# Loads as contiguous blocks, own columns on the cells' queue, and another order of the side work in a two-layer graph kernel

### What is the reference?

```python
# x: (4096, 128), adj: (4096, 4096) symmetric support, all float32
def layer0(h, adj, weight, bias):
    a = adj + eye(4096)
    d = rsqrt(sum(a, axis=1))
    return (d[:, None] * a * d[None, :]) @ (h @ weight) + bias

def layer1(z, dist, W, B):
    sens = exp(-(1.0 / dist - 1.0) ** 2 / (2.0 * 0.5 * 0.5))
    return where(dist < 1.0, sens, 0.0) @ (z @ W + B)

h = relu(layernorm(x)); x = x + layer0(h, adj, L0_gnn_weight, L0_gnn_bias)
h = relu(layernorm(x)); x = x + layer1(h, adj, L1_gnn_W, L1_gnn_B)
```

### What was edited?

The cells now lie in DRAM in the order of the loads, so that a load of several cells is one block in which a partition's cells follow each other; where the slots are neighbours too, source and target are single runs of up to 8 KB per partition. The planner adds a cost to slots that aren't neighbours, counts a load that waits up to 0.024 us as ready at once, and has other times for the engines. SyncE issues the own columns, between the cells, in place of ScalarE. The place of the degree sums among the products is set for each step; own products and edge work have other steps.

```diff
-AGAIN = {11: 5, 12: 4, 13: 8, STEPS: STEPS, STEPS + 1: STEPS}
-OWN_LOAD = [8, 9, 9, 10, 10, 11, 12, 13]
-OWN_PRODUCT = [max(s, min(2 * p + 2, STEPS)) for p, s in enumerate(OWN_LOAD)]
-EDGE_TILES = {9: 4, 10: 6, 11: 6, 12: 4, 13: 4, 15: 6, 16: 2}
+AGAIN = {11: 5, 12: 5, 13: 8, STEPS: STEPS, STEPS + 1: STEPS}
+OWN_LOAD = [7, 8, 9, 10, 10, 11, 12, 13]
+EDGE_TILES = {9: 6, 10: 2, 12: 6, 13: 6, 15: 2, 16: 2, 17: 2, 18: 4, 19: 2}
 EDGES_FROM = min(EDGE_TILES)
-DEGREE_AT = 4
-OWN_AT = 3
+DEGREE_AT = [3, 3, 4, 5, 3, 4, 3, 5, 4, 5, 5, 5, 4, 4]
+OWN_AT = 1
+OWN_LATE = 0
+COLUMN_FIRST = ()
...
-CELL_TIME, PRODUCT_TIME, SUM_TIME, DEGREE_TIME, SCALE_TIME = 0.73, 2.0, 0.7, 2.0, 5.0
-DMA_START, PE_START, TOKENS_END = 8.0, 35.0, 30.0
-APART = 20
+OWN_PRODUCT = [max(s + OWN_LATE, min(2 * p + 2, STEPS)) for p, s in enumerate(OWN_LOAD)]
+CELL_TIME, PRODUCT_TIME, SUM_TIME, DEGREE_TIME, SCALE_TIME = 0.839, 2.0, 0.7, 1.7, 4.974
+DMA_START, PE_START, TOKENS_END = 8.0, 37.45, 21.083
+APART = 14.703
+SPREAD, AT_ONCE = 0.795, 0.024
...
-            if j == (DEGREE_AT if s + 1 < STEPS else OTHER - 1):
+            if j == (DEGREE_AT[s] if s + 1 < STEPS else OTHER - 1):
...
-                cost = (wait, spare, max((holder[x] if holder[x] is not None else -1) for x in slots), stride, a)
+                apart_cost = SPREAD * len(cells) if stride > 1 and len(cells) > 1 else 0
+                cost = (wait + apart_cost, wait, spare, max((holder[x] if holder[x] is not None else -1) for x in slots), stride, a)
...
-            count = next((m for m, x in options.items() if x[0][0] == 0), max(options))
+            count = next((m for m, x in options.items() if x[0][0] <= AT_ONCE), max(options))
...
+        own_behind = {s: max([rows[s][-1]] + columns[s - 1][-1:], key=number.get) for s in set(OWN_LOAD)}
...
-                src = adj_d[r, g:g + count] if load.kind == "row" else adj_d[r:r + count, g]
+                src = adj_d[firsts[turn] * P * CELL:firsts[turn + 1] * P * CELL].rearrange("(p c e) -> p c e", p=P, e=CELL)
+                dst = cells_of(load).rearrange("p c a w -> p c (a w)")
+                if len(load.slots) > 1 and load.slots[1] - load.slots[0] == 1:
+                    src = src.rearrange("p c e -> p (c e)")
+                    dst = flat[:, load.slots[0] * CELL:(load.slots[-1] + 1) * CELL]
...
-                sp.dma_start(cells_of(load).rearrange("p c a w -> p c (a w)"), src.rearrange("c p e -> p c e")).then_inc(signal, 16)
+                sp.dma_start(dst, src).then_inc(signal, 16)
+                for p in range(PIECES):
+                    if load is own_behind[OWN_LOAD[p]]:
+                        wait_slots(sp, range(p * OWN_SLOTS // PIECES, (p + 1) * OWN_SLOTS // PIECES))
+                        sp.dma_start(own[:, p * PIECE_K:(p + 1) * PIECE_K], own_d[p].rearrange("p (k i) -> p k i", i=OWN))\
+                          .then_inc(own_in[p], 16)
...
-            def load_own(p):
-                wait_slots(act, range(p * OWN_SLOTS // PIECES, (p + 1) * OWN_SLOTS // PIECES))
-                act.dma_start(own[:, p * PIECE_K:(p + 1) * PIECE_K], own_d[p].rearrange("p (k i) -> p k i", i=OWN))\
-                   .then_inc(own_in[p], 16)
...
-                for p in range(PIECES):
-                    if OWN_LOAD[p] == s:
-                        load_own(p)
```

More of the change, by code:

```diff
@@ L19 @@
 from contextlib import ExitStack
+from itertools import accumulate
 CORES = 8
@@ L91, in order_of_loads @@
         if s + 1 < STEPS:
-            loads += groups("row", s + 1, s, PAIRS)
-            loads += groups("column", s, s + 2, STEPS)
+            row, column = groups("row", s + 1, s, PAIRS), groups("column", s, s + 2, STEPS)
+            loads += column + row if s in COLUMN_FIRST else row + column
         if s + 2 in AGAIN and s + 2 < STEPS:
@@ L243, in place @@
             loads.append(part)
-            clock["dma"] += cost[0] + CELL_TIME * count
+            clock["dma"] += cost[1] + CELL_TIME * count
             if load.kind != "again":
@@ L260, in graph_layers @@
     nc = bass.Bass("TRN2", target_bir_lowering=False)
-    adj_d = nc.dram_tensor("adj_cells", [STEPS, PAIRS, P, CELL], f32, kind="ExternalInput").ap()
     own_d = nc.dram_tensor("adj_own", [PIECES, P, PIECE_K * OWN], f32, kind="ExternalInput").ap()
@@ L271, in graph_layers @@
     loads, work, slot_of, free_after, last_load = place()
+    firsts = list(accumulate([len(x.cells) for x in loads], initial=0))
+    adj_d = nc.dram_tensor("adj_cells", [firsts[-1] * P * CELL], f32, kind="ExternalInput").ap()
     summable = [x for x in loads if x.kind in ("row", "column")]
@@ L388, in _ @@
                 sp.dma_start(xt[j], xt_d[j]).then_inc(xt_in[j], 16)
-            for load in loads:
+            for turn, load in enumerate(loads):
                 if load.over >= 0:
@@ L395, in _ @@
                     sp.wait_ge(centred, SLABS)
-                r, g = load.cells[0]
-                count = len(load.cells)
-                src = adj_d[r, g:g + count] if load.kind == "row" else adj_d[r:r + count, g]
+                src = adj_d[firsts[turn] * P * CELL:firsts[turn + 1] * P * CELL].rearrange("(p c e) -> p c e", p=P, e=CELL)
[3 more added lines that the diff above has]
+                    dst = flat[:, load.slots[0] * CELL:(load.slots[-1] + 1) * CELL]
                 if load.kind == "again":
@@ L933 @@
     nc = graph_layers()
+    loads = place()[0]
     x, adj = np.asarray(x), np.asarray(adj)
@@ L939 @@
         xs = rolled(x, first, 0)
-        cells = a[:N - OWN].reshape(STEPS, W, PAIRS, STEP_T, P).transpose(0, 2, 4, 3, 1)
+        cells = a[:N - OWN].reshape(STEPS, W, PAIRS, STEP_T, P).transpose(0, 2, 4, 3, 1).reshape(STEPS, PAIRS, P, CELL)
         own = a[N - OWN:].reshape(OWN, PIECES, PIECE_K, P).transpose(1, 3, 2, 0)
         maps.append({
-            "adj_cells": np.ascontiguousarray(cells).reshape(STEPS, PAIRS, P, CELL),
+            "adj_cells": np.concatenate([np.stack([cells[cell] for cell in x.cells], axis=1).reshape(-1) for x in loads]),
             "adj_own": np.ascontiguousarray(own).reshape(PIECES, P, PIECE_K * OWN),
```

### Where does the old version spend its time?

How to read it: one execution, slowest core, us unless ns; L and a number is a source line. 1 busy time by engine, 2 the same in 40 slices (tenths; PEclk the granted TensorE clock), 3 DMA queues, 4 the chain that set the end, 5 groups by cost and what they waited for, 6 DMA issues and landing times.

```text
span 400.0 us, 4656 instructions; the slowest of 8 cores (390.8 to 400.0 us)
## 1 busy us (share of the span) xinstructions
PE 338.8 (85%) x1172; PEld 204.9 (51%) x1172; DVE 241.2 (60%) x361; ACT 157.2 (39%) x359; POOL 16.3 (4%) x20
## 2 busy tenths in 40 slices
PE   4992692886978799997999789979989968999996
PEld 2881340442446377663644537746544546656552
DVE  0379538768586879787766369858443854512330
ACT  3243030020312303330302806999799899512200
POOL 1000000000000000000000000000130530100000
PEclk9997597796989899999999969989998995999999
DMA  7999999999999999999284999199750210000000
GB/s 198 301 320 283 280 323 278 331 295 306 280 313 273 332 295 322 293 322 325 92 224 128 305 321 329 48 308 327 251 224 0 54 52 2 28 0 2 0 1 26
DMA packets 40377, 83.92 MB, mean 210 GB/s; under 512 B 2208, under 2 KB 2720, under 8 KB 39328
## 3 DMA queue, kind: packets, MB, share of 16 engines
q1 hardware_dynamic: 38192, 74.19, 59.7%
q10 hardware_dynamic: 2160, 9.44, 7.6%
HBM read 83.36 MB, written 0.26 MB: 209 GB/s over the span
## 4 chain that ended last, share of the span: by engine, by line
PE 31%; DMA 25%; SPq 21%; ACT 11%; issue 7%; DVE 4%; ACTq 1%; DVEq 0%
SPq L406 20%; DMA store<-adj_cells 17%; DMA store<-adj_own 8%; PE bank L558 7%; PE bank L503 7%; PE bank L484 6%; PE bank L489 3%; ACT store L635 2%; PE bank L549 2%; ACT store L632 2%; PE bank L535 2%; PE bank L541 2%; PE bank L529 1%; ACT dstep L609 1%; DVE col_sum L802 1%
## 5 line engine op out<-in xcount | busy, mean ns | idle before, releaser
L484 PE MATMUL bank<-store,support 128*128 128x512 f32 x272 | 136.3, 645 | 28.5 <-DMA store<-adj_cells 25.6
L484 PEld LDWEIGHTS bank<-store,support 128*128 128x128 f32 x272 | 54.8, 207 | 87.9 <-issue 86.8
L489 PE MATMUL bank<-store,support 128*128 128x256 f32 x352 | 85.4, 390 | 5.2 <-ACT support L621 5.2
L489 PEld LDWEIGHTS bank<-store,support 128*128 128x128 f32 x352 | 68.0, 196 | 25.6 <-issue 17.7
L758 DVE TENSOR_TENSOR row_part<-row_part,store 128x1024 f32<-128x1024 f32 x42 | 51.5, 1225 | 21.8 <-DMA store<-adj_cells 19.1
L595 ACT ACTIVATE degree<-bank 128x2 f32<-128x2 f32 (+1 forms) x15 | 2.5, 168 | 156.1 <-PE bank L466 156.1
L503 PE MATMUL bank<-store,support 128*128 128x512 f32 x64 | 35.0, 700 | 10.0 <-DMA store<-adj_own 7.5
L834 DVE TENSOR_TENSOR own_sum<-own_sum,store 128x512 f32<-128x512 f32 x30 | 21.8, 726 | 14.7 <-DMA store<-adj_own 12.2
L503 PEld LDWEIGHTS bank<-store,support 128*128 128x128 f32 x64 | 13.8, 225 | 29.7 <-issue 29.6
L558 PE MATMUL bank<-store 128*128 128x512 f32 x64 | 28.5, 592 | 0.0
L714 POOL TENSOR_TENSOR store<-store,bias 128x512 f32<-128x512 f32 x8 | 15.0, 1881 | 328.9 <-DMA store<-x_tiles 328.9
(11 more groups left out here) (75 smaller groups left out, 297.3 us busy)
## 6 DMA issues: line engine op xcount, KB each, us to landing
store<-adj_cells SPq DMA_DIRECT2D x31, 1024.0 KB, 18.2
store<-adj_cells SPq DMA_DIRECT2D x35, 512.0 KB, 13.6
store<-adj_cells SPq DMA_DIRECT2D x16, 768.0 KB, 15.7
store<-adj_own ACTq DMA_DIRECT2D x8, 1024.0 KB, 8.9
store<-adj_cells SPq DMA_DIRECT2D x27, 256.0 KB, 13.6
store<-x_turned SPq DMA_DIRECT2D x8, 256.0 KB, 6.2
store<-x_tiles SPq DMA_DIRECT2D x5, 256.0 KB, 2.6
store<-x_tiles ACTq DMA_DIRECT2D x3, 256.0 KB, 8.6
```

The source lines that it names most:

```text
L484: last = pe.matmul(bank[j][:, :].rearrange("p (h w) -> p h w", w=W), support[:, k, :], cut, start=first, stop=False, skip_group_check=True)
L489: last = pe.matmul(bank[j][:, half], support[:, k, :], store[:, slot, a, :], start=first and n == 0, stop=False, skip_group_check=True)
```

### How fast was the old version?

| what | before |
|---|---|
| time, median of 3 runs | 402.65 us (401.39 to 402.96) |
| profiled execution: its time, span of its slowest core | 401.57 us, 400.0 us |
| busy: PE, DVE, ACT | 338.8, 241.2, 157.2 us |
| loads of cells | 31 of 1024 KB, 16 of 768, 35 of 512, 27 of 256 |
| bytes moved, mean rate | 83.92 MB, 210 GB/s |

### What did the forecast say?

It took loads to bound the kernel until about 180 us, then TensorE with gaps. Gains of 8, 5 and 3 us less 2 us given back made 402.65 - 14 = about 388 us, 8 times in 10 between 376 and 401.

### What happened to the run time?

New time over old: 0.9327, so faster.

The kernel after takes 375.02 us (median, 373.14 to 378.53) beside 402.8 us before on the same chip: ratio 0.9327, 95% interval 0.9253 to 0.9401, so 27.8 us less. The profiled execution has a span of 371.5 us on its slowest core, against 400.0.

A forecast was written before the change was run, and what follows sets the result against it.

The forecast's parts named there:

- bound by loads until about 180 us: Until about 180 us loads set the pace: from 60 to 80 us DMA 0.99 busy at 304 GB/s, TensorE working 10.60 us.
- longer pieces: In the 180 us bound by loads, contiguous loads up to 8 KB per partition save 5 to 11 us; 8 us taken.
- The bound: Loose limit on the loads' speedup, from 220 to 240 us: 313 GB/s at share 1.00 against 304 at 0.99.
- edge work that now meets the tail: At the end of the kernel, edge work moved from crowded steps 9 to 13 costs 2 us.
- a less crowded ScalarE: TensorE's waits for ScalarE's scaled support, 2.9 + 5.2 + 2.1 us before, shrink by 3 us.
- fewer waits of the queue of cells: Later, where TensorE bounds, the cells' queue stands still less for product slots (31.2 + 17.8 us before): 5 us gained.
- The forecast's risk: Own columns in the one queue hold up cells behind them: eight holds of 1.5 to 2 us, about 409 us; slower 0.12.
- The sum: Over the whole kernel: 8 us from loads, 5 from the queue, 3 from ScalarE, less 2 for edge work: 14 us.

### Why the forecast had the right side but half the gain

The forecast was 388 us, between 376 and 401; its terms add up to 14 us less than before. The kernel takes 375.0, 27.8 us less, just below the range. The runs part the gain, each kernel with one part more than the one ahead of it: the layout with neighbouring slots took 389.7 us (13.1 less); with the planner's times, the places of the degree sums and the repeated cell 390.7 (nothing, within the noise); with the own columns in the queue of the cells, at their new steps and places, 382.8 (8.0 less); with the edge work in its new steps 375.0 (7.8 less). The order of the parts matters, as shown below, and the other parts without the new layout were not run.

**The main cause, with just under half of the gain, is the rate of the loads, and it was mis-sized.** The forecast said that the kernel is bound by loads until about 180 us and that longer pieces move 3 to 6% faster, 5 to 11 us, of which it took 8. That the loads bind and would move faster was right; how much, and by what, was not. The rate from 40 to 140 us went from 301 to 336 GB/s, 12%, and the degree sum of step 7 came 16.3 us earlier, 162.6 to 146.3. The bound came from one stretch of the trace before, 313 GB/s, in which loads with 8 KB pieces ran beside cells in 2 KB pieces; a mixture bounds the pure case only from below. Two runs part the rate. The kernel before with contiguous blocks in 2 KB pieces moved 316 GB/s on its slowest core and 318 to 323 on the others, and took 396.8 us; the kernel after with its pieces cut to 2 KB moved 320 and took 384.3. So contiguous blocks in DRAM gave about half, and pieces of up to 8 KB, with the order inside a block that they need, the other half. The forecast priced only the second. The first half came from the column loads (several cells of one column of the grid), whose cells lay 4 MB apart, while those of a row load already lay side by side. Before, the 2 KB packets of column loads took 115 ns and those of row loads 102; with contiguous blocks both took 102. The 13.1 us of the layout with neighbouring slots alone are nearly the whole forecast from this one part.

**The edge work's cost in the tail had the wrong sign.** The forecast gave back 2 us for edge work that now meets the tail, and took 3 for a less crowded ScalarE. The waits for ScalarE's scaled support did not fall (10.2 and 10.0 us). But the tail after the last degree sum shrank from 105.6 to 98.2 us, and with the edge work alone back in its old steps it was 105.9 and the kernel took 382.8 us: 7.8 us. Before, six tiles due at step 15 kept ScalarE busy ahead of the copies that TensorE needs, a single wait of 5.5 us; spread as two to four tiles over each of the later steps, twelve tiles fit between the copies better than eight did, with 1.8 us of such waits. TensorE's granted clock gained with it: of the tail's 7.4 us, 3.3 are idle time of TensorE and 4.1 its busy time, at a clock of 0.99 against 0.94.

**The queue's standstills fell in the forecast and rose on the chip.** The forecast took 5 us from fewer waits of the queue of cells. These waits for products grew from 49.0 to 52.4 us, and SyncE waited longer for sums and newly for the own columns' slots. Yet the kernel is faster, so their length does not price the gain. The middle of the kernel did become 4.8 us shorter, as if the term had held, but for another reason. TensorE no longer waits for own columns (7.5 us before, none after); in their place stand 5.2 us at two degree sums, for VectorE to read the own products out of the bank that both use. With both the own columns (queue, steps and places) and the edge work put back as before, TensorE waited 7.0 us for own columns again and the kernel took 390.7 us; with the edge work alone put back it took 382.8.

**The middle needs the parts together.** With faster loads alone steps 8 to 14 took 136.8 us, 5.0 more than before. With the planner's times and degree places added, but not the own columns in the queue nor the edge steps, 136.3; with the own columns in the queue as well, 130.8; with the own columns and edge steps but the old planner's times and degree places, 140.8; with all, 127.0. The forecast's risk, that own columns in the one queue hold up the cells behind them, did happen with the old planner's times: behind one hold of 23.4 us in SyncE, VectorE got its row late, and TensorE stood 12.2 us at the degree sum. The kernel after has the same kind of hold, 12.3 us at the longest, and stays ahead. (The forecast's 409 us for this risk is the lower end of its own terms: eight holds of 2 us, with the other terms kept, would give 413.) Which of the planner's times, the degree places and one more repeated cell makes the difference stays open. With the own columns alone back on ScalarE's queue the kernel took 411.3 us, for 29.4 us of waits at products that had been placed early: the step at which a product stands and the queue that feeds it are one decision.

**The clock was left out.** The sum counted TensorE's idle time only. Its idle time fell by 61.2 - 47.5 = 13.7 us (span less busy time), and its busy time by 14.8 us, 338.8 to 324.0, at a mean granted clock of 0.957 against 0.915, mixtures of its two levels, 1.2 and 2.4 GHz. Busy time times clock is 310 us in both kernels, so the clock accounts for the difference. Not all of it is gain: 9.2 of the 14.8 us lie ahead of step 8, where the DMA share is 0.97 before and after and the loads set the pace. In the tail, where the DMA share is 0.07 and 0.09, the 4.1 us of busy time are time of the kernel. With the edge work alone put back as before, the tail's busy time was 95.1 us at 0.95 and its idle time 10.8, against 90.4 us at 0.99 and 7.8: shorter gaps there paid twice, as time and as clock.

### What carries over to other kernels?

Where loads set the pace, look at the order of a load in DRAM and at the length of its pieces as two separate things, and size each by a stretch that holds nothing else; a mixed stretch gives only a lower bound. Count the waits of the engine that sets the end, not those of a queue ahead of it, and remember that where it sets the end its gaps can cost clock as well (4.1 of 7.4 us in this tail). Side work belongs in small portions between the copies that the main engine needs; and the place of a product, the step of its load and the queue that issues it should be changed together, with a plan whose times fit the new rate.

### What did the runs show of the hardware?

Pieces of 2 KB did not reach the full rate: with contiguous blocks and the same plan, 320 GB/s against 336 with pieces of up to 8 KB, at a DMA share of 1.01 and 1.00. The Trainium skill, DMA: Bandwidth & Descriptors, Specifications, gives 512 B as the smallest transfer for line rate; both lengths are above it, by that there would have been no difference, and the measurement decides.

The order of the blocks alone moved the rate from 301 to 316 GB/s or more. Before, the cells of a column load lay 4 MB apart (16 cells of 256 KB), and its 2 KB packets took 115 ns against 102 in row loads, whose cells lay side by side; with contiguous blocks both took 102. The Trainium skill, DMA: Bandwidth & Descriptors, Latency and other measured facts, tells of copies at half the rate when the pitch from partition to partition is 4 MiB, and gives the channels of the memory as an inference, not verified. Here the pitch is from cell to cell, the direction agrees, the loss is smaller, and no run tries another pitch.

With all eight cores loading, no core went above 339 GB/s over 40 to 140 us in any run. The Trainium skill, HBM Reference, Specifications (TRN2), puts the share of a core at about 358 GB/s when both cores of a pair stream; the runs agree in that they stay below it.
